# A decoder layer's recurrence: float32 state product in place of split 16-bit products

**Profiler page.** The page is one execution under the profiler, slowest core; times in us unless marked ns, Lnnn a source line. Parts: engine busy times, 40 slices in busy tenths (PEclk is TensorE's granted clock), DMA queues, the critical chain, the costliest instruction groups (busy, mean ns, idle before and its releaser), DMA issues.

```text
span 1430.2 us, 37379 instructions
## 1 busy us (share of the span) xinstructions
PE 1226.7 (86%) x12152; PEld 883.8 (62%) x12152; DVE 1062.0 (74%) x3402; ACT 626.8 (44%) x1481; POOL 407.0 (28%) x556
## 2 busy tenths in 40 slices
PE   3678999999989989989989999978888888888353
PEld 2345767666757756757666766657677776767231
DVE  2757877867867877778778786447888888888794
ACT  1245565556556646556555655522222222221441
POOL 1112322322322232232223231212222222222343
PEclk7779999999999999999999999977777677786655
DMA  6544545443534544444454351111111111111122
GB/s 126 77 76 78 98 101 96 96 93 83 95 80 99 101 82 102 94 83 108 86 89 106 85 88 60 45 49 39 49 47 44 44 44 49 46 44 39 38 102 98
DMA packets 150911, 109.30 MB, mean 76 GB/s; under 512 B 13318, under 2 KB 146694, under 8 KB 150790
## 3 DMA queue, kind: packets, MB, share of 16 engines
q1 hardware_dynamic: 148800, 107.59, 34.5%
q10 hardware_dynamic: 1990, 0.12, 0.1%
HBM read 69.65 MB, written 37.75 MB: 75 GB/s over the span
## 4 chain that ended last, share of the span: by engine, by line
PE 76%; DVE 8%; DMA 7%; issue 4%; ACT 3%; POOL 1%; SPq 0%; ACTq 0%; POOLq 0%; DVEq 0%
PE bank L519 12%; PE bank L703 12%; PE bank L532 9%; PE bank L553 8%; PE bank L651 8%; PE bank L565 7%; PE bank L511 5%; PE bank L672 4%; PE bank L618 4%; DVE uh L1077 4%; DMA out_dram<-xres 4%; ACT xres L741 2%; PE bank L595 2%; PE bank L540 2%; PE bank L682 2%
## 5 line engine op out<-in xcount | busy, mean ns | idle before, releaser
L960 DVE TENSOR_REDUCE mx<-bank 128x2 f32<-128x512 f32 x512 | 345.5, 680 | 212.2 <-PE bank L565 197.8
L741 ACT ACTIVATE pool<-bank 128x512 f32<-128x512 f32 x512 | 305.3, 599 | 339.5 <-PE bank L553 335.1
L565 PE MATMUL bank<-ka,pool 96*128 96x256 bf16 x1024 | 201.6, 279 | 36.2 <-DMA pool<-q_parts 25.4
L553 PE MATMUL bank<-pool,kb 97*128 97x512 bf16 x512 | 197.8, 388 | 14.5 <-issue 14.3
L741 ACT ACTIVATE xres<-bank 128x64 f32<-128x64 f32 x256 | 57.4, 224 | 289.7 <-PE bank L703 289.7
L565 PEld LDWEIGHTS bank<-ka,pool 96*128 96x128 bf16 x1024 | 99.3, 100 | 128.9 <-DMA pool<-q_parts 26.9
L703 PE MATMUL bank<-uh,Apart 128*128 128x32 f16 x3072 | 125.2, 184 | 47.7 <-DVE uh L1077 45.7
L703 PEld LDWEIGHTS bank<-uh,Apart 128*128 128x128 bf16 x3072 | 103.2, 101 | 95.4 <-DVE uh L1077 93.0
L672 PE MATMUL bank<-WoT,xres 128*128 128x128 f32 x512 | 149.9, 389 | 4.0 <-ACT xres L741 3.9
L532 PE MATMUL bank<-pool,vst 128*32 128x256 f32 x2048 | 144.0, 392 | 10.4 <-issue 5.8
L319 POOL TENSOR_TENSOR qres<-qf,qpart 128x512 f32<-128x512 f32 x32 | 37.2, 1163 | 308.3 <-ACT qpart L741 308.3
(11 more groups left out here) (127 smaller groups left out, 2285.8 us busy)
## 6 DMA issues: line engine op xcount, KB each, us to landing
pool<-q_parts SPq DMA_DIRECT2D x192, 128.0 KB, 5.1
q_parts<-qpart SPq DMA_DIRECT2D x32, 384.0 KB, 2.7
xin<-in_x_dram SPq DMA_DIRECT2D x32, 256.0 KB, 3.0
xres<-in_x_dram SPq DMA_DIRECT2D x32, 256.0 KB, 3.1
cin<-in_ctx_dram SPq DMA_DIRECT2D x32, 256.0 KB, 3.8
x_rows<-xres SPq DMA_DIRECT2D x32, 256.0 KB, 2.2
drive_rows<-drive SPq DMA_DIRECT2D x32, 256.0 KB, 2.1
cin<-drive_rows SPq DMA_DIRECT2D x64, 128.0 KB, 3.5
```

The lines of the kernel that those rows point to most:

```text
L553: pe.matmul(sbank[step % 2][:, :], kb[0:MROW + 1, r, kt * P:(kt + 1) * P], qx[0:MROW + 1, r, h:h + 2, :], start=True, stop=True).then_inc( ...
L565: ins = pe.matmul(mbank[step % 2][:, e * S:(e + 1) * S], qx[0:MROW, r, h + e, m * P:(m + 1) * P], ka[0:MROW, r, :], start=True, stop=True)
L741: act.activation(dst, src, func, **kw).then_inc(V(signal), 1)
L960: dve.tensor_reduce(mx[:, s.ring(MAXES, 2), H * m + h:H * m + h + 2], mbank[step % 2][:, :].rearrange("p (e q) -> p e q", e=2), AX_X, ALU. ...
```

**Old kernel.**

- median time: 1432.74 us
- profiled execution: span, beside the three measured times: 1430.2 us, beside 1432.07, 1432.74 and 1436.42 us
- TensorE matmul busy: 1226.7 us (86%)
- TensorE weight load busy: 883.8 us (62%)
- VectorE busy: 1062.0 us (74%)
- ScalarE busy: 626.8 us (44%)
- GpSimd busy: 407.0 us (28%)
- L703 on the chain that ended last: 12%
- L1077 on that chain: 4%
- granted clock, 960 to 1300 us: 0.71 to 0.79

**Task.**

```python
def step(carry, xs):
    r, state = carry
    qt, kt, vt = xs
    r = decay * r + kt * vt
    retained = (qt * r).reshape(B, D)
    inp = retained @ Wi.T + bi
    gate = jax.nn.sigmoid(inp @ Wg.T + bg)
    blended = gate * state + (1.0 - gate) * inp
    state = jnp.tanh(blended @ A.T + inp @ Bm.T)
    out = state @ Wo.T + bo
    return ((r, state), out)
```

**Change tried.** The matrix is kept whole in float32 (`inp`, which holds it scaled) and u is float32, so that a step has four products of a 128x128 weight with 128x32 moving values. Before it had twenty: three parts of the matrix with `uh` and two with `ul`, for two blocks of rows and two of columns.

```diff
-        Apart = sb("Apart", [P, 3, KD, D], BF16)
...
-        uh = sb("uh", [P, 2, KD, B], F16)
-        ul = sb("ul", [P, 2, KD, B], F16)
...
-            pe.wait_ge(V("a_parts"), 3)
+            pe.wait_ge(V("a_scaled"), 1)
...
-                    pe.wait_ge(V("u_high"), n * 16 + (q + 1))
-                    for rhs, ws in ((uh, 3), (ul, 2)):
-                        for k in range(KD):
-                            if rhs is ul:
-                                pe.wait_ge(V("u_low"), n * 32 + (2 * q + k + 1))
-                            for w in range(ws):
-                                for m in range(KD):
-                                    ins = pe.matmul(acc[:, m], Apart[:, w, k, m * P:(m + 1) * P], rhs[:, q % 2, k, :],
-                                                    start=False, stop=(rhs is ul and k == KD - 1 and w == ws - 1),
-                                                    skip_group_check=True)
+                    pe.wait_ge(V("u_full"), n * 16 + (q + 1))
+                    for k in range(KD):
+                        for m in range(KD):
+                            ins = pe.matmul(acc[:, m], inp[:, k, m * P:(m + 1) * P], u[:, q % 2, k, :], start=False,
+                                            stop=(k == KD - 1), skip_group_check=True)
                     ins.then_inc(V("step_summed"), 1)
...
-                wait(act, V("u_full"), n * 32 + (8 * i - 8))
+                wait(act, V("u_full"), n * 16 + (4 * i - 4))
...
             dve.tensor_scalar(inp[:, :, :], AT[:, :, :], -2.0 / GATE_SCALE, None, ALU.mult).then_inc(V("a_scaled"), 1)
-            dve.wait_ge(V("a_scaled"), 1)
-            dve.tensor_copy(Apart[:, 0], inp[:, :, :]).then_inc(V("a_parts"), 1)
-            dve.wait_ge(V("a_parts"), 1)
-            dve.tensor_tensor(mix[:, :, :], inp[:, :, :], Apart[:, 0], ALU.subtract).then_inc(V("a_scaled"), 1)
-            dve.wait_ge(V("a_scaled"), 2)
-            dve.tensor_copy(Apart[:, 1], mix[:, :, :]).then_inc(V("a_parts"), 1)
-            dve.wait_ge(V("a_parts"), 2)
-            dve.tensor_tensor(Apart[:, 2], mix[:, :, :], Apart[:, 1], ALU.subtract).then_inc(V("a_parts"), 1)
...
-                    dve.tensor_tensor(uh[:, j], g, last, ALU.mult).then_inc(V("u_high"), 1)
-                    for k in range(KD):
-                        dve.tensor_tensor(u[:, j, k], g[:, k], last[:, k], ALU.mult).then_inc(V("u_full"), 1)
-                    for k in range(KD):
-                        dve.wait_ge(V("u_full"), halves[k])
-                        dve.tensor_tensor(ul[:, j, k], u[:, j, k], uh[:, j, k], ALU.subtract).then_inc(V("u_low"), 1)
+                    dve.tensor_tensor(u[:, j], g, last, ALU.mult).then_inc(V("u_full"), 1)
```

More of the change, by code:

```diff
@@ L232, in bass_decoder_layer @@
             csq_ready r_ready gated inp_ready th_ready gate_ready mixed drive_ready drive_stored kv_copied w8_cast
-            a_scaled a_parts state_zero gates_ready drive_turned u_high u_full u_low step_summed state_ready rows_ready
+            a_scaled state_zero gates_ready drive_turned u_full step_summed state_ready rows_ready
             x3_ready ln3_stats ln3_moments ln3_eps ln3_rstd xn3_ready amax_ready x3_biased
@@ L1068, in step16 @@
                     last = state_of((q - 1) % 16)
-                    summed, *halves = (v if isinstance(n, int) else dve.compute_val(v)
-                                       for v in (n * 16 + q, n * 32 + (2 * q + 1), n * 32 + (2 * q + 2)))
+                    summed = n * 16 + q if isinstance(n, int) else dve.compute_val(n * 16 + q)
                     if isinstance(n, int) and n == 0 and q == 0:
```

**Predicted.** The prediction took the serial 256-step recurrence as the bound: +0.13 us a step, times 256, is +33 us, less some 3 us of matrix splitting ahead of the loop, making 1462 us, with a range of 1415 to 1530.

**After the run.** Run time went up by 18.8%.

| | before | after |
|---|---|---|
| median time | 1432.75 us (1432.07 to 1436.42) | 1701.15 us (1697.84 to 1708.69) |
| span of the profiled execution (its own time 1708.69 us after) | 1430.2 us | 1706.9 us |
| first to last state product | 954.1 to 1319.5 us, 365.4 us, 1.43 us a step | 960.9 to 1596.7 us, 635.8 us, 2.49 us a step |
| granted clock, mean of the span | 0.875 | 0.756 |

The ratio is 1.188, with a 95% interval of 1.1851 to 1.191: slower by 268 us. Between the two traces the span grew by 277 us and the recurrence alone by 270.4 us, so nearly all of it lies there.

What follows compares the result with a forecast made beforehand.

Steps and rivals of the forecast that it cites:

- the other 0.54 us of a step: Recurrence step outside the stretch from state product to tanh: stays at 0.54 us of 1.27 us at the high clock.
- The size of a record: State product: each of eight float32 records put at 0.055 to 0.08 us high, twice as much low; least certain term.
- a third to a half: State product: share of L672's 0.15 us a record taken for a record of 32 columns with as wide a load.
- 0.7 us high and 1.2 us low: State product of a step: forecast time of the four float32 matmuls at the high and the low clock.
- case of a low clock throughout: Whole recurrence: the clock stays low throughout, kernel at about 1515 us; slower had chance 0.68 in all.
- its 0.76: Recurrence: mean granted clock of the stage, read as high for half of the time.
- The 0.13 us: Recurrence: time added to each step, times 256 giving +33 us.
- its 1.5 and 1.43 us: Recurrence: new step of about 1.5 us with some GpSimd interference, against 1.43 us a step before.
- the 0.16 us between 1.27 and 1.43 us: Recurrence: gap between a high-clock step and the mean step, put down to interference with GpSimd.
- The 3 us for the splitting of the matrix: Ahead of the recurrence loop: some 3 us saved as the matrix is no longer split.
- alone saves next to nothing: VectorE in the recurrence: dropping the splitting of u saves almost nothing, as its lower half is ready about in time.
- the way to the other side: Recurrence: one VectorE operation ends GpSimd interference while float32 loads hide behind each other, 1415 us; chance of faster 0.25.

**Why the prediction was wrong.**

The main cause: a float32 product of a 128x128 weight is two records, each with its own weight load. One load starts 0.21 us after the other at the low clock (eight records in 1.91 us) and 0.11 us after it at the high one (eight in 1.08 us, seen right behind idle matmuls that raised the clock), while twenty 16-bit loads took 0.56 us, 0.03 us each. Eight slow pairs of load and matmul replace twenty fast ones, on a path where nothing hides them, and the granted clock is 0.50 throughout. The step went from 1.43 to 2.49 us, 256 times: 270 us by the two traces, 268 us by the medians.

**The path.** The prediction took the recurrence for a serial loop in which only the stretch from the state product to the tanh changes, and left the other 0.54 us of a step as they were. That held: the stretch grew from 0.73 to 1.95 us, the rest stayed at 0.54 us, and the recurrence took 270 of the 277 us by which the two spans differ.

**The size of a record: the step that failed first.** The prediction counted eight records a step, rightly. It took the product with `WoT` (L672 before the change, L669 after), whose two records have 128 moving columns, at 0.15 us a record at the high clock beyond a fixed part of 0.17 us, and cut that to "a third to a half", 0.055 to 0.08 us, because the new records have 32 columns. But these columns weren't what the time was for. With 16 moving columns in place of 32 the changed kernel's eight records took 1.89 in place of 1.91 us and the kernel 1691.3 in place of 1701.15 us. The weight has 128 columns either way. The product was forecast at 0.7 us high and 1.2 us low, and measured 1.08 and 1.91 us: split in the prediction's way, 0.104 us a record go with the clock and 0.25 us are fixed. Even its own case of a low clock throughout, 1515 us, is 186 us short. The kernel before had rows that told it, the loads of two `WoT` records at the high clock, and those of twelve 16-bit matmuls:

```profile
1102.67 0.30 PEld L672 LDWEIGHTS bank<-WoT,xres 128*128 128x128 f32 x2
...
1103.42 0.36 PEld L703 LDWEIGHTS bank<-uh,Apart 128*128 128x128 bf16 x12 [0.45 <-DVE uh L1077]
```

That it is the load, and not another fixed cost of a float32 pair, is argued from these rows: no run changed the width of the weight.

The Trainium skill, "TensorE: Matmul & The Clock Gate", section "Weight-path perf modes", says that the fast weight load is on where the number of weights is 128 and the type isn't float32. The traces agree: a 16-bit load takes 0.03 us, and float32 loads start 0.11 to 0.21 us apart. The same page's section "LDWEIGHTS (loading the stationary operand)" puts a load at its columns divided by 1.2 GHz; for 128 columns that makes 107 ns, an estimate from the page's formula. At the high clock the float32 loads come near it (0.11 us apart), and at the low clock the measured 0.21 us is twice it, so here the measurement decides.

**The clock: the second step that failed.** The prediction left it at its 0.76 and put the case of a low clock among the tails. It was 0.50 for the whole recurrence. Had it been high throughout, a step would be 1.65 us, as measured right behind a burst of 24 idle 16-bit matmuls put into the changed kernel to raise the clock, and the change would cost about (1.65 - 1.43) x 256 = 56 us; the other (2.49 - 1.65) x 256 = 215 us are what the low clock costs with float32 loads. These 56 us are worked out from 18 single steps at the high clock; no run held the clock for the whole recurrence. Against the prediction's 1.56 us a step (1.43 + 0.13): at half of each clock the true records would give about (1.65 + 2.49) / 2 = 2.07 us, so the record's size is 0.51 us of the miss and the clock 0.42 us. Taken the other way round the clock's part is smaller, since the prediction's own low product was only 0.5 us dearer than its high one.

**The sum.** The 0.13 us that the prediction added a step doesn't follow from its 1.5 and 1.43 us, whose difference is 0.07 us. The other 0.06 us can only stand for interference with GpSimd, without a source of their own. None of it was left: in the changed kernel all steps from tanh to tanh took 2.49 us, and no product of u ran beside GpSimd. So the 1.22 us by which the stretch up to the tanh grew came to 1.06 us a step, since the 0.16 us between 1.27 and 1.43 us went. The 3 us for the splitting of the matrix can't be seen: from the last product of the first stage to the first state product both kernels take between 5 and 6 us.

**What lowers the clock.** Not a float32 state product: the kernel before with four 16-bit products a step, the other parts of the split left out, had 0.50 as well and took 1328.6 us. Not a TensorE without work by the profile's count: in the changed kernel it was busy for 100%. Twenty products with five VectorE operations between the steps had 0.76, and twenty with one such operation had 0.90. The number of records doesn't tell the clock by itself: in 100 us of the recurrence there were 1576 at 0.76, 1757 at 0.90, 631 and 423 at 0.50, but the stage before it kept 1.00 with 440 in 60 us, most of them of 256 or 512 columns. One or two idle matmuls of 512 columns a step didn't raise it (1726.0 and 1808.8 us, both at 0.50), where it rose within 24 of them back to back. What decides it stays open.

**VectorE.** The prediction said that the saved VectorE work "alone saves next to nothing", and named its interference with GpSimd as the way to the other side. For an undisturbed step that was near (1.27 to 1.24 us at the high clock). But the kernel before with one VectorE product a step in place of five operations took 38 us less (1394.18 us, ratio 0.9728, 0.9692 to 0.9764), 28 us of them in the 60 steps in which GpSimd's L352 runs beside VectorE: 1.79 us there before, 1.31 us after. So the interference was rightly named and undervalued, but it couldn't turn the result: in the changed kernel VectorE waits 1.6 us for each tanh.

**What to carry to other kernels.**

Don't count matmuls alone, count weight loads by type: where few columns moved past each weight, four float32 products took 1.08 to 1.91 us and twenty 16-bit ones about 0.7 us. Take the cost from the load's own row, at both clocks. And ask of a change that thins out TensorE's instructions whether the clock stays: here the float32 product took 1.8 times as long at the low clock (1.91 for 1.08 us), a short 16-bit one hardly longer (0.50 for 0.47 us).

**What the runs showed of the hardware.**

- The granted clock was 0.50 while TensorE's records covered 100% of a stretch (423 in 100 us). So a full busy share didn't go with a high clock here.
- Twelve 16-bit matmuls took 0.47 us at the high clock and 0.50 us at the low one, eight float32 records 1.08 and 1.91 us.
- A burst of 24 matmuls of 512 columns brought the clock to 1.00; two of them a step, for 256 steps, left it at 0.50.
- Halving the moving columns from 32 to 16 left the distance of two float32 loads at 0.21 us, and shortened the matmul's own record from 401 to 374 ns.
- A VectorE product of 128x64 took 0.71 us in place of 0.23 us while GpSimd's product of 128x256 ran beside it.
- Float32 products appear as two loads and two matmuls each in the trace, the transposes by L679 as one.
